# Row statistics of the second layer's token attention, moved into the next slot of VectorE's order

**Profile.** The page is one execution under the profiler, slowest core; times in us unless marked ns, Lnnn a source line. Parts: engine busy times, 40 slices in busy tenths (PEclk is TensorE's granted clock), DMA queues, the critical chain, the costliest instruction groups (busy, mean ns, idle before and its releaser), DMA issues. The chain is left out here.

```text
span 3744.1 us, 73944 instructions
## 1 busy us (share of the span) xinstructions
PE 3627.6 (97%) x30558; PEld 2699.8 (72%) x30558; DVE 2347.5 (63%) x4257; ACT 1547.0 (41%) x3181; POOL 1372.5 (37%) x1113
## 2 busy tenths in 40 slices
PE   8999999999999999999999999999999999999997
PEld 5878778778787887867756556666666666667785
DVE  5676757666666757645555332667767676767557
ACT  2232333332323233224433322466666666666444
POOL 3252525243333425202221120255555555563322
PEclk9999999999999999999999999999999999999999
DMA  4222222222222122320040365212112112101000
GB/s 150 71 70 60 70 71 71 68 73 61 71 54 75 40 80 60 93 74 24 24 141 24 112 243 196 66 56 69 47 50 66 56 39 72 52 21 45 26 2 24
DMA packets 156763, 259.05 MB, mean 69 GB/s; under 512 B 20944, under 2 KB 63568, under 8 KB 154640
## 3 DMA queue, kind: packets, MB, share of 16 engines
q1 hardware_dynamic: 121872, 188.15, 15.9%
q0 software_dynamic: 13104, 47.98, 3.8%
q10 hardware_dynamic: 21456, 18.20, 2.5%
HBM read 221.16 MB, written 33.13 MB: 68 GB/s over the span
## 5 line engine op out<-in xcount | busy, mean ns | idle before, releaser
L1604 POOL TENSOR_TENSOR context_partial<-context_partial,context_weights_t 128x512 f32<-128x512 f32 x300 | 381.5, 1272 | 316.1 <-ACT context_weights_t L1632 299.6
L635 PE MATMUL swishmax_bank<-ahead_stream,ahead_w 128*128 128x512 f32 x1024 | 475.7, 607 | 11.1 <-DMA ahead_stream<-in_context_t_dram 7.1
L1813 PE MATMUL context_bank<-ahead_stream,ahead_staged 128*128 128x512 f32 x1024 | 475.1, 607 | 2.2 <-PEq L1181 1.7
L467 ACT COPY swishmax_raw<-swishmax_score 128x1024 f32<-128x1024 f32 x128 | 129.5, 1012 | 616.5 <-PE swishmax_score L606 614.0
L447 POOL TENSOR_TENSOR swishmax_partial_sum<-swishmax_partial_sum,swishmax_exps 128x512 f32<-128x512 f32 x96 | 123.9, 1290 | 648.4 <-ACT swishmax_exps L473 648.1
L1713 DVE TENSOR_TENSOR context_weights_t<-context_weights_t,context_spread 128x512 f32<-128x512 f32 x512 | 315.0, 681 | 59.4 <-ACT context_spread L1628 55.8
L635 PEld LDWEIGHTS swishmax_bank<-ahead_stream,ahead_w 128*128 128x128 f32 x1024 | 184.8, 190 | 211.9 <-issue 192.1
L1813 PEld LDWEIGHTS context_bank<-ahead_stream,ahead_staged 128*128 128x128 f32 x1024 | 184.6, 190 | 203.0 <-issue 187.4
L1632 ACT ACTIVATE context_weights_t<-context_weights_t 128x512 f32<-128x512 f32 x512 | 298.8, 626 | 63.7 <-DVE context_weights_t L1713 61.8
L1622 ACT COPY context_weights_t<-context_score 128x512 f32<-128x512 f32 x512 | 262.4, 599 | 141.1 <-PE context_score L1769 140.3
L1822 PEld LDWEIGHTS context_bank<-ahead_w,ahead_stream 128*128 128x128 f32 x2304 | 275.7, 192 | 54.8 <-issue 54.2
(11 more groups left out here) (386 smaller groups left out, 6598.8 us busy)
## 6 DMA issues: line engine op xcount, KB each, us to landing
ahead_stream<-in_context_t_dram SPq DMA_DIRECT2D x78, 1024.0 KB, 6.9
swishmax_context<-in_context_dram POOLq DMA_DIRECT2D x32, 1024.0 KB, 5.8
swishmax_down<-_L_xattn_value_down_dram SPq DMA_DIRECT2D x64, 256.0 KB, 3.4
swishmax_up<-in_L_xattn_value_up_dram SPq DMA_DIRECT2D x32, 512.0 KB, 6.9
ahead_values<-ahead_staged SPq DMA_DIRECT2D x14, 1024.0 KB, 8.8
context_values<-ahead_values SPq DMA_DIRECT2D x56, 256.0 KB, 3.3
experts_w<-in_L_ffn_W_dram SPq DMA_DIRECT2D x16, 512.0 KB, 12.5
context_shift<-context_minima ACTq DMA_DIRECT2D x32, 256.0 KB, 3.5
```

Source lines behind the costliest of these rows:

```text
L635: last = nc.tensor.matmul(bank_t[:], w_key[:, k, g * P:(g + 1) * P], context_t[:, c, k, :], start=k == 0, stop=k == DC - 1)
L1604: link(nc.gpsimd.tensor_tensor(acc, acc, w_t[:, :, k, :], ALU.add))
L1813: last = nc.tensor.matmul(bank_t[:], w["k"][:, k, g * P:(g + 1) * P], context_t[:, c, k, :], start=k == 0, stop=k == DC - 1)
```

**Timings so far.**

- time, median of 3 runs: 3746.71 us (3736.56 to 3753.25)
- the profiled execution's own time: 3745.92 us
- its span in the profile: 3744.1 us
- granted TensorE clock, mean: 0.992
- PE busy: 3627.6 us (97%)
- DVE busy: 2347.5 us (63%)
- ACT busy: 1547.0 us (41%)
- POOL busy: 1372.5 us (37%)
- key and query maxima of the features, L2093: x64, from 3488.1 to 3696.4 us
- the same, mean of one: 685 ns
- statistics of the nets' rows, L158: x8, from 3537.1 to 3725.1 us

**Task.**

```python
x = x + _L1_xattn_ref(_layernorm(x), ctx, ctx, ...)
x = x + _L1_attn_ref(_layernorm(x), ...)
x = x + _L1_ffn_ref(_layernorm(x), ...)

# _L1_attn_ref: 16 heads of 32, m = 128 features
phiQ = favorplus_features(Q, proj) * inv_sqrt_m     # exp(xw - max(xw)) * exp(-0.5 |x|^2) + EPS
phiK = favorplus_features(K, proj) * inv_sqrt_m
KV = jnp.einsum('bhtm,bhtd->bhmd', phiK, V)
Ksum = jnp.sum(phiK, axis=2)
out_heads = einsum(phiQ, KV) / (einsum(phiQ, Ksum) + EPS)
return merged(out_heads) @ Wo.T + bo

# _L1_ffn_ref: 64 scalars a row, a net of 16 hidden units for each
s = x @ Win + bin_
h = relu(s[..., None] * W1 + b1)
return (sum(h * W2) + b2) @ Wout + bout
```

**Modification.** The step `later` of batch t - 2 stood at the end of slot t. It now stands in slot t + 1, behind the first key maximum and VectorE's two feature copies, and ahead of the steps `early` and of the second to fourth key maximum. Only the last slot (t = 9) keeps that of batch 7 at its end. No other engine's list is changed, and the number of instructions is the same.

```diff
@@ dve_slot(t) @@
-            out = [("max", t - 1, KEY, 0)] * c + [("features_t", t - 2, 1), ("features_t", t - 2, 3)] * o + early
+            out = [("max", t - 1, KEY, 0)] * c + [("features_t", t - 2, 1), ("features_t", t - 2, 3)] * o + [("later", t - 3)] * (t >= 3) + early
             out += [("max", t - 1, KEY, r) for r in (1, 2, 3)] * c + [("den", t - 2, 0)] * o
             out += [("side", t, QUERY)] * p + [("norm", t + 1)] * (t + 1 < B) + turned
             out += [("max", t - 1, QUERY, r) for r in range(HG)] * c + [("side", t, KEY)] * p
             out += middle + [("heads", t - 2)] * o + late + [("norms", t, QUERY), ("norms", t, KEY)] * p
             out += [("feature", t - 1, QUERY, r) for r in (0, 1)] * c + [("output", t - 2, 0)] * o
             out += [("feature", t - 1, QUERY, r) for r in (2, 3)] * c + [("sums", t - 1, 0)] * c
-            return out + [("stats", B - 1)] * (t == 2) + [("later", t - 2)] * o + end
+            return out + [("stats", B - 1)] * (t == 2) + [("later", t - 2)] * (t == B + 1) + end
```

**Effect.** The kernel needs nearly the same time, 0.23% more.

| | before | after |
|---|---|---|
| time, median of 20 runs each | 3745.02 us | 3753.76 us |
| ratio of after to before, 95% interval | | 1.0023 (1.0014 to 1.0031) |
| the profiled execution's own time | 3745.92 us | 3756.10 us |
| its span | 3744.1 us | 3754.3 us |
| from the denominator (L2208) of slot 2 to the end of the span | 233.0 us | 241.4 us |

The change costs 8.7 us, 0.23%. The spans differ by 10.2 us; 1.9 us of that lie ahead of the denominator of slot 2, where both kernels have the same order of steps, so the stage is compared from that denominator on. There the traces differ by 8.3 us. Of the waits for the key exponentials in the table, one of 0.4 us on each side lies ahead of slot 2.)

The account below looks back on a forecast made before the run. The prediction took TensorE to nearly fill slots of about 28 to 34 us; losses of 2.5 + 1 + 1 + 0.5 us, less 1 us gained in slot 3, made about 4 us net, so 3750 us, range 3739 to 3762.

Parts of the forecast that it names:

- the path through the exponentials: Slots 6 to 8: later key maxima delay ScalarE's exponentials, and TensorE's query scores need all four; 2.5, 1 and 1 us lost.
- Earlier denominators: Slot 7: denominator some 0.7 us earlier; at most 1 us in each of five slots, swallowed except 1 us in slot 3.
- slots without Newton steps would gain less: Slots whose statistics have no Newton steps: the earlier denominator is worth less than the 1 us at most.
- VectorE idles 2.5 us at the slot's start: VectorE, slot start: about 2.5 us idle, time which the statistics used to fill.
- the later key maxima start 2.5 us later: VectorE: second to fourth key maximum start some 2.5 us later, and ScalarE's exponentials follow them.
- Slot 8 loses 2.5 us: Slot 8: the exponentials already set when the query scores start, so the slot loses about 2.5 us.
- Slots 6 and 7 lose about 1 us each: Slots 6 and 7: query scores have some 1.5 us of room against the delay, so each loses about 1 us.
- Its way to a slower time: Delay runs through side copies, squares and norms: six slots at 3 us, 18 us, 3765 us; over 0.5% slower: chance 0.03.
- The tail loses 0.5 us: Tail: about 0.5 us lost, since its statistics now start behind the transposes.
- The forecast's sum of losses: Slots 8, 6, 7 and the tail: 2.5 + 1 + 1 + 0.5 lost; 1 us gained in slot 3.

**Why the prediction was right in direction and half in size.**

The forecast was 3750 us, some 4 us or 0.1% more, within a range of 3739 to 3762 us; measured were 3753.76 us against 3745.02, ratio 1.0023 (1.0014 to 1.0031), some 8.7 us more. The direction and the path through the exponentials were right; two of its losses were sized at half or less, and the clock was left out.

**The main cause of the outcome.** A slot is one of the ten rounds of the schedule (t in the code); the time of a slot is taken from the start of its denominator matmuls (`den` on TensorE) to the next slot's, and the stage from that of slot 2 to the end. VectorE takes its steps in a fixed order. Before, 3.2 us of row statistics and Newton steps filled the time in which it would else have waited for TensorE's next key scores. Put behind the first key maximum and the feature copies, they leave it idle for 2.25 us, and then they and the norm stand ahead of the second to fourth key maximum and the denominator. All of those come 2.8 to 3.2 us later in slots 6 to 8, counted from the slot's key scores, and TensorE, which nearly fills those slots, waits: from denominator to denominator they take 2.3, 2.9 and 3.5 us more. With 0.9 us of that work put back at the end of the slot the stage was 5.0 us shorter again. With only batch 3's statistics put back, slot 6 went from 36.0 to 33.1 us and slots 7 and 8 stayed. These lengths are read from one profiled execution of each kernel, two of the changed one; the total times of these two kernels, 3749.31 and 3748.99 us, can't be told from the changed kernel's.

**Earlier denominators, at most 1 us in each of five slots: right.** TensorE's waits for the two copies went from 8.5 to 4.9 us in 8 times, 0.5 to 1.0 us in each of five slots. With only the three batches moved that need no Newton steps, the stage was 0.9 us shorter than before and the time the same (ratio 0.9996, 0.9983 to 1.0008). The forecast also said that slots without Newton steps would gain less, and that fits only two of the three: slots 4 and 5 gained nothing and slot 3 gained the 1 us that its sum gave it. From slot 5 to slot 6, where the sum had no gain, it was 0.6 us.

**VectorE idles 2.5 us at the slot's start, and the later key maxima start 2.5 us later: right for the idle time, short for the delay.** The idle time was 2.25 us and 0.18 us more between the copies; the delay was 3.2, 3.2 and 2.8 us at the second key maximum of slots 6, 7 and 8. In slots 6 and 7 some 0.4 us of it is a Newton multiplication that was held up beside GpSimd (last section).

**Slot 8 loses 2.5 us, since its query scores already wait for the exponentials: right in mechanism, 1 us short by the clock.** The wait grew from 2.54 to 5.85 us, and the slot by 3.5 us: 3.3 us of wait and 1.2 us for the slow matmuls behind it, less 1.0 us of shorter wait ahead of the next denominator. With all key maxima put ahead of the statistics the wait fell to 2.49 us and the slot by 1.9 us. Two runs show the clock's 1.2 us. With TensorE kept busy through the wait, the part from the denominator to the nets' transposes was 1.2 us shorter (the slot stayed at 28.3 us, since the clock then fell a little later, behind a wait of 1.8 us for VectorE's additions). And with this slot's order as before, one execution had the fall and took 25.8 us instead of 24.6. Without the clock the loss is some 2.3 us, close to the forecast.

**Slots 6 and 7 lose about 1 us each: this is the step that failed.** The prediction took 2.5 us of delay less 1.5 us of room ahead of the query scores, and its sum has no other path. Its way to a slower time was that the delay runs on through side copies, squares and norms at 3 us in each of six slots, 18 us; the traces show 11 us lost, in three slots and the tail.
- In slot 7 the exponentials ended 1.7 us before the query scores started, so the room was about as said; the wait was 1.79 us, and 0.5 us of it came back as a shorter wait ahead of the next denominator. That is 1.3 us for the forecast's 1. But the granted clock fell to its lower level behind the wait (0.50 from 3670 to 3672 us, 1.00 from 3660 to 3668), and the scores and the query projections took 1.85 and 4.76 us instead of 1.17 and 3.84, 1.6 us more. Kept busy through the wait, TensorE kept its clock and the slot was 1.6 us shorter. So the wait cost nearly twice itself. The forecast had no term for the clock. The Trainium skill ("TensorE: Matmul & The Clock Gate", Part 1) says that a gate passes half or all of the clock's pulses to TensorE by how busy it has lately been; the trace agrees, with 1.00 and 0.50 granted.
- In slot 6 three new waits add up to 2.3 us: 1.04 us of the nets' second transpose for the PSUM bank that VectorE empties in the denominator, 0.58 us of the query scores, 0.67 us of the nets' input matmuls for a copy of ScalarE. Another 0.5 us went where these waits break up runs of matmuls, and 0.5 us came back as a shorter wait ahead of the next denominator. Only the second of the three was in the forecast. With the key maxima ahead of the statistics that slot stayed at 36.2 us, and the wait lay on the norm and the bank.

**The tail loses 0.5 us: wrong in size.** From the last denominator to TensorE's last matmuls it took 28.24 us against 25.98, 2.3 us more, with a new wait of 1.82 us for a net's norm, which now stands behind the statistics. With the order of the tail as before it took 25.97 us, and with 0.9 us of the work put back at the end of the slot 26.43 us. The span shows only 1.1 us of the loss, as the output's store ended 1.1 us later in the profile of the kernel before than in all the others.

The forecast's sum of losses was 5 us, with 1 us gained. The traces show 11.0 us lost up to the last matmuls and 1.6 us gained, and 1.1 us less for the store: 8.3 us. Of the 6 us that the forecast's losses lack, the clock's falls in slots 7 and 8 are 2.8 us, the tail is 1.8 us and slot 6 is 1.3 us. How the remaining losses divide between exponentials, norms and banks isn't settled to the tenth: these paths lie side by side, and taking one away lets the next appear.

**What to carry to other kernels.**

In an engine with a fixed order, a step that nothing waits for is best where the engine would else wait for another one; before moving it, count the idle time that its place opens and everything that then stands behind it, not only the one step that comes earlier. A delay on a helper engine has to be followed to every buffer that it empties and every norm or bias that it makes, as the first path that is checked can hide a second of the same length, which here it did in slot 6. Where the main engine is nearly full, price a new wait with the slow stretch that may follow it: here 1.8 us of wait cost 3.4 us.

**What the runs showed of the hardware.**

- The granted clock fell behind a wait of 1.8 us in slot 7 in three profiles (the changed kernel twice, and with batch 3's statistics put back), and not behind one of 0.84 us. But behind the same wait of 2.54 us in slot 8 it fell in one run and not in another of the same order (scores 2.09 and 1.17 us), and behind a later wait of 1.8 us in slot 8 it fell with the waits filled (2.02 us for eight matmuls) and not in the kernel before (1.16 us). The length of the last wait alone doesn't say whether it falls.
- Two of the small Newton multiplications on VectorE, which take 0.16 us, took 0.55 and 0.61 us in the trace after. Both started as GpSimd started its addition to the key features (3625.56 beside 3625.48, 3661.46 beside 3661.45). VectorE's and GpSimd's rows of slot 7:

```profile
3661.46 0.61 DVE L172 TENSOR_TENSOR nets_early_x_tmp<-nets_early_x_rstd 128x1 f32<-128x1 f32 x1
...
3662.49 0.16 DVE L172 TENSOR_TENSOR nets_early_x_tmp<-nets_early_x_rstd 128x1 f32<-128x1 f32 x1
```

```profile
3661.45 1.49 POOL L1998 TENSOR_SCALAR features_features<-features_features 128x512 f32<-128x512 f32 x1 [24.71 <-ACT features_features L2023]
```

Both ended 0.62 to 0.63 us after GpSimd's instruction had started, and one that started later than that was not held up (0.16 us at 3694.07, within a GpSimd instruction from 3693.18 to 3694.67). It isn't new with the change: before, VectorE's small bias additions behind the key maxima were held up alike, two of them in slot 7 (0.47 and 0.45 us instead of 0.16), where only one is after. So the second key maximum of slot 7 comes 0.4 us later by it, but the last bias addition ends only 0.1 us later by it. Beside GpSimd's additions of two tensors, which take 1.27 us, VectorE was held up for the whole of one; these rows are from the kernel before:

```profile
3694.45 0.77 DVE L2095 TENSOR_TENSOR features_exp_bias<-features_neg_max,features_half_norm 128x4 f32<-128x4 f32 x1
```

```profile
3693.93 6.18 POOL L2003 TENSOR_TENSOR whole_x<-whole_x,nets_early_bias_out 128x512 f32<-128x512 f32 x5
```

The Trainium skill ("SBUF — State Buffer", SBUF: two separate sides) says that a VectorE instruction with two SBUF inputs and a GpSimd instruction that reads SBUF exclude each other for a whole instruction. The traces agree beside GpSimd's additions of two tensors (1.29 us from its start to VectorE's end in these rows), and not beside its addition of a constant, where 0.62 us of 1.49 us were closed. That it is this port wasn't tried on its own.
